# Attention with routed experts, 32 tiles in a software pipeline: the attention output split in its own layout and transposed by DMA, and the router's two products folded into one weight

## The edit

The attention output `o` is split where it lies: ScalarE writes its high part (`out_high`), VectorE its low part (`out_low`), into space that other tensors leave free at that time, and SyncE issues two DMA transposes into `ot_h` and `ot_l`, between those of the softmax parts 0 and 1. O0 and O1 go away. The router weight and the keys are multiplied once, at the end of iteration 0 (`fold_router`), to a 1024 x 64 weight, which is split as the others; R, r and S become one product S of 24 matmuls with 64 columns. The companion order changes, `times_values` comes one step later in each group, VectorE does the top-k before the second half of the queries, and the gating is cut in two (`gates`, `gated`). At the start the second tile's statistics come behind the query weight's.

```diff
-TURNS = ((("O0", "c"), ("X0", "d"), ("R", "d"), ("S", "d"), ("k", "a")),
-         (("X1", "d"), ("O1", "c"), ("r", "d"), ("z", "d"), ("m", "a")))
+TURNS = ((("X0", "d"), ("S", "d"), ("k", "a")),
+         (("X1", "d"), ("z", "d"), ("m", "a")))
-TURN_AT = {6: "O0", 9: "X0", 10: "X1", 13: "O1", 15: "R", 18: "r", 20: "S", 28: "z", 37: "m", 50: "k"}
+TURN_AT = {8: "X0", 9: "X1", 14: "S", 27: "z", 37: "m", 50: "k"}
-TAIL_TURN_AT = {22: "R", 48: "r", 52: "S", 42: "z"}
+TAIL_TURN_AT = {22: "S", 42: "z"}
...
                 turn_probs(on, 0)
                 if "b" in on:
                     stack_queries(i, on, 1, 2)
+                if "c" in on:
+                    sp.wait_ge(o_hi, on["c"] + 1)
+                    sp.sem_inc(sync_at, 1)
+                    sp.wait_ge(o_lo, on["c"] + 1)
+                    sp.sem_inc(sync_at, 1)
+                    for src, dst in zip(o_parts(i), (ot_h, ot_l)):
+                        sp.dma_start_transpose(dst[:, :, :], src).then_inc(ot_turned, 16)
                 turn_probs(on, 1)
...
-                        pe.wait_ge(*turned(i, "O0"))
-                        pe.wait_ge(*turned(i, "O1"))
+                        pe.wait_ge(ot_turned, 32 * on["c"] + 32)
...
-                if name in ("O0", "O1"):
-                    pe.wait_ge(o_done, 8 * on["c"] + (4 if name == "O0" else 8))
-                    turn_blocks(i, name, o, 4 * int(name[1]))
-                elif name in ("X0", "X1"):
+                if name in ("X0", "X1"):
                     pe.wait_ge(ln_done[1], on["d"] + 1)
                     turn_blocks(i, name, x1_norm, 4 * int(name[1]))
...
-                elif name == "R":
+                elif name == "S":
                     pe.wait_ge(*turned(i, "X0"))
                     pe.wait_ge(*turned(i, "X1"))
                     b, use = turn_at(i, name)
                     pe.wait_ge(turn_free[b], use)
+                    dst = turn[b][:, 0:EXPERTS]
                     for k in range(KT):
-                        pe.matmul(turn[b][:, 0:2 * ROUTER], x1t_h[:, k, :], wr_hl[:, k, :], start=(k == 0), stop=False)
-                        m = pe.matmul(turn[b][:, 0:ROUTER], x1t_l[:, k, :], wr_hl[:, k, 0:ROUTER], start=False, stop=(k == KT - 1))
+                        pe.matmul(dst, x1t_h[:, k, :], wr_hl[:, k, 0:EXPERTS], start=(k == 0), stop=False)
+                        pe.matmul(dst, x1t_h[:, k, :], wr_hl[:, k, EXPERTS:2 * EXPERTS], start=False, stop=False)
+                        m = pe.matmul(dst, x1t_l[:, k, :], wr_hl[:, k, 0:EXPERTS], start=False, stop=(k == KT - 1))
                     m.then_inc(turn_ready[b], 1)
...
+            def fold_router():
+
+                pe.wait_ge(w_loaded[WR, 0], 16)
+                pe.wait_ge(keys_loaded, 16)
+                for h in range(2):
+                    pe.wait_ge(fold_copied, h)
+                    for j in range(4):
+                        t = pe.transpose(lin[2][0:ROUTER, j * P:(j + 1) * P], wr_raw[:, 4 * h + j, :], ident[:, :])
+                    t.then_inc(fold_turned, 1)
+                pe.wait_ge(fold_copied, 2)
+                for k in range(KT):
+                    m = pe.matmul(lin[2][:, k * EXPERTS:(k + 1) * EXPERTS], wr_turned[:, k * P:(k + 1) * P], keys_sb[:, :], start=True,
+                                  stop=True)
+                m.then_inc(fold_ready, 1)
...
-                    if step % SLOT == 3:
+                    if step % SLOT == 4:
                         times_values(on, step // SLOT)
...
+            def out_low(i, on):
+                h, l = o_parts(i)
+                dve.wait_ge(o_hi, on["c"] + 1)
+                dve.wait_ge(o_done, 8 * on["c"] + 8)
+                dve.tensor_tensor(l, o, h, ALU.subtract).then_inc(o_lo, 1)
...
-                if c:
-                    turn_low(i, "O0", ot_h[:, 0:4, :], ot_l[:, 0:4, :])
-                head_out(i, on, 1)
                 if d:
                     turn_low(i, "X0", x1t_h[:, 0:4, :], x1t_l[:, 0:4, :])
                     turn_low(i, "X1", x1t_h[:, 4:8, :], x1t_l[:, 4:8, :])
                 query(i, on, 0)
+                head_out(i, on, 1)
                 if b:
                     value_low(on)
                 weight_job(i, 1)
                 head_max(on, 2)
+                if c:
+                    out_low(i, on)
                 if d:
-                    route_sum(i, on)
-                if c:
-                    turn_low(i, "O1", ot_h[:, 4:8, :], ot_l[:, 4:8, :])
-                if d:
-                    route_turn(i, on)
+                    top_k(i, on)
                 query(i, on, 1)
...
+            def out_high(i, on):
+                if at(i, 2):
+                    act.wait_ge(w_lo[WO], BLOCKS[WO])
+                else:
+                    b, use = lin_at(i - 1, "B0" if in_tail(i - 1) else "W1")
+                    act.wait_ge(lin_ready[b], use + 1)
+                if not at(i, 2):
+                    act.wait_ge(ot_turned, 32 * on["c"])
+                act.wait_ge(o_done, 8 * on["c"] + 8)
+                act.activation(o_parts(i)[0], o, ACT.Copy).then_inc(o_hi, 1)
```

More of the change, by code:

```diff
@@ L60 @@
 TAIL_LINEAR = ((("W0", "c"),), (("W1", "c"), ("B0", "d")), (("A", "d"), ("B1", "d")))
-TURNS = ((("O0", "c"), ("X0", "d"), ("R", "d"), ("S", "d"), ("k", "a")),
-         (("X1", "d"), ("O1", "c"), ("r", "d"), ("z", "d"), ("m", "a")))
-HIGH_FIRST = ("O0", "O1", "X0", "X1", "z")
+TURNS = ((("X0", "d"), ("S", "d"), ("k", "a")),
+         (("X1", "d"), ("z", "d"), ("m", "a")))
+HIGH_FIRST = ("X0", "X1", "z")
 QROWS = 33
@@ L133, in xattn_ffn_kernel @@
         wkv_raw = sb("wkv_raw", [P, KT, 2 * KV])
-        wr_hl = sb("wr_hl", [P, KT, 2 * ROUTER], F16)
-        wr_raw = sb("wr_raw", [P, KT, ROUTER])
-        keys_sb = sb("keys_sb", [ROUTER, EXPERTS])
+        wr_hl = sb("wr_hl", [P, KT, 2 * EXPERTS], F16)
         bq_hl = sb("bq_hl", [P, D], F16)
@@ L181, in xattn_ffn_kernel @@
         pt = sb("pt", [P, 2, 2 * GROUP, P], F16)
+        wr_raw = pt[:, 0, 0:2, :].rearrange("p j t -> p (j t)").bitcast(F32).rearrange("p (k r) -> p k r", k=KT)
+        keys_sb = pt[0:ROUTER, 1, 0, :].bitcast(F32)
         inv_sum = sb("inv_sum", [P, 2, GROUP])
@@ L184, in xattn_ffn_kernel @@
         ot_h, ot_l = (wkv_raw[:, n, :].bitcast(F16).rearrange("p (k t) -> p k t", k=KT) for n in (4, 5))
+        on_late = [spare[WB][:, n, :].bitcast(F16) for n in range(2)]
+        on_first = [spare[WO][:, n, :].bitcast(F16) for n in range(2)]
         x_res = spare[WQ][:, 2:4, :].rearrange("p b n -> p (b n)")
@@ L192, in xattn_ffn_kernel @@
         rstd = [sb(f"rstd{n}", [P, 1]) for n in (1, 2)]
-        route = sb("route", [P, ROUTER])
-        route_t = sb("route_t", [ROUTER, P])
+        wr_turned = x_res[0:ROUTER, :]
+        wr_keys = wkv_raw[:, 4, :].rearrange("p (k e) -> p k e", k=KT)
         score, struck8, struck16 = (sb(n, [P, EXPERTS]) for n in ("score", "struck8", "struck16"))
@@ L224, in xattn_ffn_kernel @@
         const_ready = sem("const_ready")
+        fold_turned, fold_copied, fold_ready, fold_kept = (sem(n) for n in ("fold_turned", "fold_copied", "fold_ready", "fold_kept"))
         x_loaded, ctx_loaded, res_loaded, out_stored = (sem(n) for n in ("x_loaded", "ctx_loaded", "res_loaded", "out_stored"))
@@ L249, in xattn_ffn_kernel @@
         res_biased = sem("res_biased")
+        o_hi, o_lo, ot_turned = (sem(n) for n in ("o_hi", "o_lo", "ot_turned"))
         top_a_done, struck8_done, top_b_done, struck16_done = (
@@ L332, in turned, with o_parts @@
             return turn_free[b], use + 1
+        def o_parts(i):
+            return on_first if at(i, 2) else on_late
         def residual(tile):
@@ L638, in tail_iteration @@
                     if g == 0:
-                        for name in ("O0", "X0", "X1"):
+                        for name in ("X0", "X1"):
                             turn_step(i, on, name)
@@ L642, in tail_iteration @@
                     for n, step in enumerate(TAIL_STEPS[g]):
-                        if g == 2 and n == 0:
-                            turn_step(i, on, "O1")
                         if step in TAIL_TURN_AT:
@@ L658, in iteration @@
                         turn_step(i, on, TURN_AT[step])
-                    if step % SLOT == 3:
+                    if step % SLOT == 4:
                         times_values(on, step // SLOT)
                     linear_step(i, on, step)
+                if at(i, 0):
+                    fold_router()
                 if at(i, 2):
                     pe.wait_ge(w_lo[WR], 1)
-                    pe.wait_ge(keys_loaded, 16)
                     pe.wait_ge(w_lo[WA], BLOCKS[WA])
@@ L699, in pair_max, with fold_router @@
                 weight_max(n, j, raw[n][:, PAIR * j:PAIR * (j + 1), :])
+            def fold_router():
+                for h in range(2):
+                    dve.wait_ge(fold_turned, h + 1)
+                    dve.tensor_copy(wr_turned[:, h * HALF:(h + 1) * HALF], lin[2][0:ROUTER, :]).then_inc(fold_copied, 1)
```

(60 more changed lines are left out.)

## The program it belongs to

```python
x = x + attn(layernorm(x), ctx)                     # Wq, Wk, Wv, Wo with biases; 32 heads of 32, 8 key/value heads
n = layernorm(x)
q = einsum('bsd,rd->bsr', n, Wq_w)                  # router: 1024 -> 16
scores = einsum('bsr,er->bse', q, keys)             # 16 -> 64 experts
top_vals, top_idx = top_k(scores, 16)
gate = softmax(top_vals) spread over the 64 experts
z = einsum('bsd,nd->bsn', n, A_w)                   # 1024 -> 64 experts x 8
x = x + einsum('bsn,on->bso', z * gate, B_w) * 2.0  # 512 -> 1024
```

## Baseline

| | |
|---|---|
| median of three | 1725.78 us |
| profiled execution, its time / its span | 1725.85 us / 1724.0 us |
| busy: PE, DVE, ACT, POOL | 1516.5 us (88%), 1189.8 (69%), 846.4 (49%), 595.3 (35%) |
| chain that ended last, by engine | PE 82%, DVE 6%, issue 6%, ACT 2% |
| 700 to 1130 us, nine tiles: span, PE busy, DVE busy, granted clock, DMA share | 430.00 us, 408.75, 317.15, 0.99, 0.48 |

### Profiler output for the unedited kernel

The page is one execution under the profiler, slowest core; times in us unless marked ns, Lnnn a source line. Parts: engine busy times, 40 slices in busy tenths (PEclk is TensorE's granted clock), DMA queues, the critical chain, the costliest instruction groups (busy, mean ns, idle before and its releaser), DMA issues.

```text
span 1724.0 us, 44949 instructions
## 1 busy us (share of the span) xinstructions
PE 1516.5 (88%) x15872; PEld 1071.3 (62%) x15872; DVE 1189.8 (69%) x2517; ACT 846.4 (49%) x1768; POOL 595.3 (35%) x548
## 2 busy tenths in 40 slices
PE   0564589999999999999999999999999999999887
PEld 0554366666666666666666666667666667666443
DVE  3665457777777777777777777777777776776553
ACT  1444645555455455455455455455555544555430
POOL 1222633334333333334333333334433333333220
PEclk9876789999999999999999999999999999999899
DMA  9332344455444444455544544455545454444320
GB/s 360 98 88 59 65 102 108 109 125 122 119 107 113 121 108 114 100 120 127 120 107 102 123 108 108 106 121 128 121 120 113 101 124 103 105 116 98 87 68 25
DMA packets 395780, 192.46 MB, mean 112 GB/s; under 512 B 352699, under 2 KB 377403, under 8 KB 394076
## 3 DMA queue, kind: packets, MB, share of 16 engines
q1 hardware_dynamic: 395740, 191.94, 45.7%
HBM read 66.01 MB, written 16.78 MB: 48 GB/s over the span
## 4 chain that ended last, share of the span: by engine, by line
PE 82%; DVE 6%; issue 6%; ACT 2%; POOL 1%; DMA 1%; SPq 1%; DVEq 0%; POOLq 0%; ACTq 0%
PE lin L501 49%; PE lin L516 17%; PE turn L483 5%; PE scores L608 3%; DVE score_max L781 2%; PE pv L626 1%; PE pv L625 1%; PE pv L624 1%; DVE wkv_raw L771 1%; ACT wkv_raw L1138 1%; PE turn L492 1%; DVE amax L676 1%; PE lin L513 1%; DMA pt<-wkv_raw 1%; PE turn L595 1%
## 5 line engine op out<-in xcount | busy, mean ns | idle before, releaser
L1138 ACT ACTIVATE wkv_raw<-scores,exp_bias,exp_scale 128x128 f32<-128x128 f32 x1024 | 383.9, 456 | 502.9 <-DVE exp_bias L786 502.9
L1318 POOL TENSOR_TENSOR wkv_raw<-wkv_raw 128x512 f16<-128x512 f32 x256 | 297.1, 1161 | 773.1 <-ACT wkv_raw L1126 766.0
L516 PE MATMUL lin<-xt_h,wq_space 128*128 128x128 f16 x4096 | 398.1, 225 | 0.9 <-DVE wq_space L695 0.9
L516 PE MATMUL lin<-xt_l,wq_space 128*128 128x128 f16 x2048 | 380.0, 225 | 0.0
L501 PE MATMUL lin<-wo_space,wkv_raw 128*128 128x512 f16 x1536 | 367.6, 383 | 0.0
L516 PEld LDWEIGHTS lin<-xt_h,wq_space 128*128 128x128 f16 x4096 | 327.3, 101 | 2.2 <-DVE wq_space L695 1.2
L501 PEld LDWEIGHTS lin<-wo_space,wkv_raw 128*128 128x128 f16 x1536 | 142.4, 98 | 147.9 <-issue 6.0
L786 DVE TENSOR_SCALAR exp_bias<-score_max,exp_scale 128x4 f32<-128x4 f32 x256 | 186.7, 729 | 39.2 <-POOL exp_scale L1306 10.6
L781 DVE TENSOR_REDUCE score_max<-scores 128x4 f32<-128x512 f32 x256 | 175.2, 685 | 50.3 <-PE scores L608 45.8
L516 PEld LDWEIGHTS lin<-xt_l,wq_space 128*128 128x128 f16 x2048 | 206.2, 101 | 0.0
L501 PE MATMUL lin<-a_space 128*128 128x512 f16 x768 | 191.8, 383 | 3.6 <-DVE a_space L771 2.9
(11 more groups left out here) (132 smaller groups left out, 2518.2 us busy)
## 6 DMA issues: line engine op xcount, KB each, us to landing
x_in<-x SPq DMA_DIRECT2D x32, 512.0 KB, 3.9
ctx_raw<-ctx_t SPq DMA_DIRECT2D x32, 512.0 KB, 3.8
qt<-qf_h SPq DMA_DIRECT2D x512, 32.0 KB, 1.9
wq_space<-x SPq DMA_DIRECT2D x31, 512.0 KB, 3.4
out<-wo_space SPq DMA_DIRECT2D x31, 512.0 KB, 2.9
qt<-qf_l SPq DMA_DIRECT2D x256, 32.0 KB, 2.3
wq_space<-wq SPq DMA_DIRECT2D x4, 1024.0 KB, 10.3
wo_space<-wo SPq DMA_DIRECT2D x4, 1024.0 KB, 9.7
```

The source lines that it names most:

```text
L516: m = pe.matmul(dst, w[:, KT * h + n, e * P:(e + 1) * P], t[:, n, :], start=False, stop=(n == KT - 1 and p == 2))
L1138: e = act.activation(probs[:, g % 2, head], scores[g % 2][:, head], ACT.Exp, bias=exp_bias[:, g % 2, j:j + 1], scale=exp_scale[:, 0:1])
L1318: pool.tensor_tensor(p_l[par], probs[:, par, :], p_h[par], ALU.subtract).then_inc(p_lo, 1)
```

## Measured

New time over old: 0.9563, so faster.

The kernel after takes 1648.63 us (median of four runs, 1644.3 to 1652.33) against 1724.34 us before (a fourth run of that kernel was added): ratio 0.9563, 95% interval 0.9533 to 0.9593. The forecast of 1645 us was 4 us too low, inside its range.

The account below looks back on a forecast made before the run. TensorE was taken to bound the kernel: 2.36 + 1.1 - 0.4 = 3.1 us saved per tile, times 29 full iterations, 89 us; 1726 - 89 + 8 = 1645 us, range 1620 to 1680.

Parts of the forecast that it names:

- this wait and its fall: At X0 on TensorE: the 2.36 us wait per tile for turn0 goes, as X0 then needs only its input.
- The work taken from TensorE: Per tile on TensorE: O0, O1 and R, r, old S removed, S of 0.65 us added; net about 1.1 us less.
- What is left over of waiting: At X0 or S on TensorE: 0.4 us of waiting per tile stays after the change.
- the way to a slower kernel: SyncE's wait for both output halves delays later softmax parts: 4 us of new waits per tile, about 1760 us; slower 0.05.
- the start and the tail: The fold at the end of iteration 0 and DMA latency ahead of W1 in the tail cost some 8 us in all.

## Review

### Why the prediction was right, and where its terms were not

**The main cause.** Ahead of X0, the transpose of the second norm's output, TensorE sat 2.0 us a tile on average in the kernel before, because X0's PSUM bank was held by O0, the transpose of the attention output, whose low part VectorE read late. It read it late because a tiny `tensor_scalar` of VectorE ahead of it (0.23 us alone) was held for 2.30 us, until a 2.34 us addition of GpSimd, begun 0.07 us earlier, had ended. In five tiles of 24, moreover, the granted clock fell to 0.50 for some 3.4 us just behind this wait, which made the tile some 1.45 us longer. With only GpSimd's addition moved a little later, the wait fell to 0.32 us, the falls of the clock were gone, and the kernel took 1667.02 us, 0.9711 of the time before; with only X0 and X1 put ahead of O0 on all engines it took 0.9627; the whole change gives 0.9563.

I forecast this wait and its fall, and that step was right: 2.36 us in the stretch that I read, 0.18 after. The mechanism behind it I had only in part: I quoted the 2.30 us instruction without asking why it was long, and I put nothing down for the clock. And the size came right over the whole loop by luck. The wait itself was 2.0 us there, since four tiles of 24 had the short one, and the clock's falls, 0.3 us a tile, made up about the rest: the loop's period of 48.26 us less 45.90, that of the same work without any wait (next paragraph), is 2.36 us.

**The work taken from TensorE: right.** The change takes O0, O1 and the router's small products away and adds the folded one; I put the difference at 1.1 us a tile. Without its waits the loop's period is 45.90 us with only GpSimd's addition moved (46.22 less 0.32) and 44.81 us after the change (45.87 less 0.88 and 0.18): 1.09 us. O0 and O1, the transposes of the attention output's two halves, are 0.88 of it (0.44 each in the timeline). The router's three products took 0.88 us in one tile (0.41, 0.11 and 0.36) and the folded one 0.70.

**What is left over of waiting: the term that was mis-sized.** I allowed 0.4 us a tile; it was 1.06 (0.88 for `pt`, the transposed softmax part, at the fourth head group, and 0.18 for the norm ahead of X0). I had named the mechanism, SyncE's wait for both parts (high and low) of the attention output ahead of the next softmax part, but as the way to a slower kernel, with waits in several groups and 4 us a tile. It struck one group of eight. With the softmax part issued ahead of the attention output that wait was gone, yet the period fell by only 0.36 us, since z, the transpose of the gated product, then waited 0.45 us. So the period fell by 2.39 us, not 3.1: over 29 iterations 69 us, not 89.

**The start: missed, and it made up for that.** I put the start and the tail together at 8 us lost, a guess with no row behind it, for the router's fold and the latency of the new transposes in the tail. The fold did cost: with the router folded alone, the first output store came 5.4 us later. But the second tile's statistics, moved behind the query weight, freed VectorE of a 20.17 us wait for a DMA, and TensorE began at 29.97 instead of 46.65 us. With the old start put back in the changed kernel it took 1664.31 us instead of 1648.63, and the first store came 14.4 us later. In the profiled executions of before and after, the first store comes 8.6 us earlier in all, and the tail did not lose: from the last of 27 stores in the loop to the end it took 199.5 us in place of 207.0. The two executions differ by 78.1 us, of which 29 iterations make 69, so what lies outside them gained 9 us where I had 8 lost. That I stood 4 us off the measured time thus comes from two misses of opposite sign, some 20 us in the loop and some 17 outside it: the sum was better than its terms.

**The rivals.** That TensorE's smaller load is the cause: not so, since the order alone, with every matmul in place, reached the same 45.87 us period as the whole change. The transposes by DMA save 0.88 us of work there, and the wait for `pt` takes as much. That the fold is the cause: alone it gave 0.9926. The smaller parts of the change (`times_values` a step later, the earlier top-k, the gating in two) were not run one by one, and what each is worth stays open.

### What to carry to other kernels

When a bottleneck engine waits for a PSUM bank, follow the chain one step further than the releaser: ask why that reader was late, and look at what GpSimd does at the same time. A small VectorE instruction that takes ten times its usual time and ends with a GpSimd instruction is such a place, and moving one of the two is cheaper than redesigning the work around it. Moving it does not remove the meeting, though: the GpSimd instruction then runs beside another one of VectorE, and that one has to have slack. When a DMA is put into an in-order issue queue with a wait, put it behind whatever is ready sooner, and look for the next producer that has just enough slack, as it takes part of the gain. And read the first 50 us of a trace apart: one wait for the second tile of x was worth as much there (14.4 us) as 0.5 us in every tile.

### What was unexpected of the hardware

- A 128x4 `tensor_scalar` on VectorE takes 0.23 us, but in 92 of 192 cases from 270 to 1430 us of the kernel before it took 0.73 to 2.39 us, and each of these ended within 0.04 us of a GpSimd `tensor_tensor`. At the addition of the output bias a start 0.07 us or more ahead decided it, and so TensorE's wait had two sizes, 2.3 and 0.3 us, within one execution.
- An idle time of TensorE of 2.2 to 2.5 us was followed by a fall of the granted clock to 0.50 in five of twenty cases and not in the other fifteen. Each fall added some 1.45 us to its tile.
- The runs scatter more in kernels that have the near-tie in TensorE's path: thirteen runs of the kernel before lay between 1708.17 and 1724.27 us, four with GpSimd's addition moved between 1666.72 and 1667.89 us. That the tie and the clock's falls behind it are the reason for the scatter is likely and not shown, since only one execution of each was profiled.
- Twelve DMA transposes a tile gave the DMA engines a share of 0.57 in the loop, where ten gave 0.51 at the same period of 45.87 us and 0.48 before. They made no wait of their own once the queue's order was right.
